# The first expert layer: input stage and routing as one stage, second biases at the head of the experts' stage

## The diff under test

For the first layer, one stage (tiles `mr_`) stands for the input and routing stages. TensorE does transposes and logits of all 8 images, then the shared expert image by image, two images interleaved; after image 0 it does the rank products, and after images 3, 4 and 5 a third of the placing products each. VectorE does the routing. What VectorE did for the shared expert is done by ScalarE (copies out of PSUM) and GpSimd (the middle product, the addition to `h`, the scaling of `s_w2`). The one-hots are built in the place of `xn`, four pairs of tiles at a time, so that a further pair waits for the products of an earlier one. The row stores are split in two. `AddB2` gets its PSUM banks from its caller and, in the first layer, runs at the head of the experts' stage in the banks of `pg` and `pl`; TensorE waits for its last addition ahead of the first expert tile. The second layer keeps its stages.

```diff
+def shared_routing_phase(nc, h, ident, m, comb, te, idcols, tocols, wcols, wd):
...
+        def _(pool):
...
+            def middle(b):
+                for f in range(FC):
+                    pool.wait_ge(l_ready, b * FC + f + 1)
+                    pool.wait_ge(g_ready, b * FC + f + 1)
+                    G.tensor_tensor(mid[b % 2][:, f], mid[b % 2][:, f], gl[b % 2][:, f], ALU.mult).then_inc(mid_ready, 1)
+
+            middle(0)
+            for b in range(B):
+                if b + 1 < B:
+                    middle(b + 1)
+                for u in range(IT):
+                    pool.wait_ge(ys_ready, b * IT + u + 1)
+                    G.tensor_tensor(h[:, b * IT + u, :], h[:, b * IT + u, :], ys[b % 2][:, u], ALU.add).then_inc(y_done, 1)
...
+            dve.wait_ge(rows_out, 16 * 2 * B)
+            dve.wait_ge(xt_ps, B)
+            for g in range(GB):
+                t = 2 * g
+                free(dve, pair_ps, g - HOTS + 1)
+                own(V.tensor_tensor(hot_t(g)[:, :, :, 0], count[:, 0:M].unsqueeze(1).unsqueeze(1).to_broadcast([TS, 2, K, M]),
+                                    tile_f[:, t:t + 2].unsqueeze(3).to_broadcast([TS, 2, K, M]), ALU.is_equal))
+                V.tensor_tensor(hot_p(g), count[:].unsqueeze(1).unsqueeze(1).to_broadcast([TS, 2, K, ETILE]),
+                                part_f[:, t:t + 2].unsqueeze(3).to_broadcast([TS, 2, K, ETILE]), ALU.is_equal)
...
+        def _(pe):
...
+            def first_layer(b):
+                for f in range(FC):
+                    n = b * FC + f
+                    free(pe, g_ready, n - 1)
+                    for c in range(KC):
+                        last = mm(pa[:, n % 2, 0:SP], w1[:, c, FS + f * P:FS + f * P + P], xT[:, c, b], start=c == 0, stop=c == KC - 1)
+                    last.then_inc(g_ps, 1)
+                    free(pe, l_ready, n - 1)
+                    for c in range(KC):
+                        last = mm(px[:, n % 2, 0:SP], w1[:, c, f * P:f * P + P], xT[:, c, b], start=c == 0, stop=c == KC - 1)
+                    last.then_inc(x_ps, 1)
...
+            for b in range(B):
                 pe.wait_ge(xn_ready, b + 1)
...
+                free(pe, xt_ready, b)
+                transpose_image(nc, pa, xn[:, b * IT:(b + 1) * IT], ident).then_inc(xt_ps, 1)
+                if b == 0:
+                    pe.wait_ge(g_in, 16)
+                else:
+                    logits(b - 1)
+            logits(B - 1)
+            pe.wait_ge(w_in, 16 * 3)
+            pe.wait_ge(w2_ready, FC)
+            first_layer(0)
+            for b in range(B):
+                if b + 1 < B:
+                    first_layer(b + 1)
+                second_layer(b)
+                if b == 0:
+                    ranks()
+                if b in (3, 4, 5):
+                    for g in range((b - 3) * HOTS, (b - 2) * HOTS):
+                        places(g)
...
+def experts_phase(nc, h, ident, m, comb, te, idcols, tocols, wcols, wd):
...
+            if m.first:
+                add_b2.load(sp)
             for r in range(R):
                 load(0, r)
...
+            if m.first:
+                add_b2.products(pe)
             transposes(0, 0)
+            if m.first:
+                pe.wait_ge(add_b2.ct_ready, add_b2.GT)
+                pe.wait_ge(add_b2.b_done, add_b2.GB)
             four_tiles(0, first=True)
...
+            if m.first:
+                add_b2.copies(act)
             copy_x(0, 0)
...
+            if m.first:
+                dve.sem_inc(add_b2.comb_ready, 1)
+                for pair in range(add_b2.GB):
+                    add_b2.add(dve, pair)
```

More of the change, by code:

```diff
@@ L713, in __init__ @@
         self.by_pick = self.picked.rearrange("(k n) d -> k n d", k=picks)
-def moe0_input_phase(nc, h, ident, m, lg):
+def shared_routing_phase(nc, h, ident, m, comb, te, idcols, tocols, wcols, wd):
     FC = FS // P
-    E = m.E
-    with Phase(nc, "mi0") as ph:
+    E, K, M, C = m.E, m.K, m.M, m.C
+    PAIR = 2 * K * ETILE
+    SPLIT = TS // 16 * 16
+    with Phase(nc, "mr") as ph:
         sb, sem = ph.sb, ph.sem
-        xn, xT = [sb(f"xn{q}", [TS, IT, D]) for q in range(2)], [sb(f"xT{q}", [P, KC, SP]) for q in range(2)]
+        xn, xT = sb("xn", [TS, NT, D]), sb("xT", [P, KC, B, SP])
         gw = sb("gw", [P, KC, E])
@@ L726, in moe0_input_phase @@
         cols = sb("cols", [P, 3, FC])
-        gl, mid = sb("gl", [P, FC, SP]), sb("mid", [P, FC, SP])
+        gl, mid = [sb(f"gl{q}", [P, FC, SP]) for q in range(2)], [sb(f"mid{q}", [P, FC, SP]) for q in range(2)]
+        ys = [sb(f"ys{q}", [TS, IT, D]) for q in range(2)]
         norm = Norm(ph)
[L729 to L732, removed]
@@ L733, in moe0_input_phase @@
-        g_ps, x_ps, g_ready, mid_ready, y_ps, y_done = (sem(n) for n in (
-            "g_ps", "x_ps", "g_ready", "mid_ready", "y_ps", "y_done"))
-        stored = [sem(f"stored{q}") for q in range(2)]
-        block = ph.block()
+        lg, work, tmp = sb("lg", [TS, NT, E]), sb("work", [TS, NT, E]), sb("tmp", [TS, NT, E])
+        oh = sb("oh", [TS, K, NT, E])
+        sel, top, wts = sb("sel", [TS, NT]), sb("top", [TS, NT, K]), sb("wts", [TS, NT, K])
+        ex, ssum = sb("ex", [TS, NT, K]), sb("ssum", [TS, 2, NT])
@@ new lines, in shared_routing_phase @@
+        mask, cum = sb("mask", [TS, NT, E]), [sb("cum0", [TS, NT, E]), sb("cum1", [TS, NT, E])]
+        rank, slot = sb("rank", [TS, NT, E]), sb("slot", [TS, NT, K])
+        tile_f, part_f, tile_i = sb("tile_f", [TS, NT, K]), sb("part_f", [TS, NT, K]), sb("tile_i", [TS, NT, K], I32)
+        lost, past = sb("lost", [ETILE, M]), [sb(f"past{k}", [ETILE, M]) for k in range(K - 1)]
+        place, token = sb("place", [ETILE, M]), sb("token", [ETILE, M])
+        zero = sb("zero", [B, D])
+        count, tok = sb("count", [TS, ETILE]), sb("tok", [TS, NT, K])
@@ new lines, in shared_routing_phase @@
+        e5, ti = sb("e5", [TS, 5, E]), sb("ti", [TS, E], I32)
+        tef, cmp = sb("tef", [1, M]), sb("cmp", [1, M, E])
+        desc, real, padslot = sb("desc", [TS, E]), sb("real", [TS, NT]), sb("padslot", [TS, NT, K])
+        iot = sb("iot", [1, M])
+        tri, ones = sb("tri", [TS, TS]), sb("ones", [TS, TS])
+        pa, px = ph.ps("pa", 2), ph.ps("px", 2)
+        plog, prank = ph.ps("plog"), ph.ps("prank")
+        py = [ph.ps(f"py{q}") for q in range(2)]
+        pid, pc = plog[:, 0, 0:2 * M], prank[0:TS, 0, BANK - E:BANK]
@@ new lines, in shared_routing_phase @@
+        g_in, w_in, c_in, wd_in, own_v = (sem(n) for n in ("g_in", "w_in", "c_in", "wd_in", "own_v"))
+        xn_ready, xt_ps, xt_ready, lg_ps, rows_out = (sem(n) for n in ("xn_ready", "xt_ps", "xt_ready", "lg_ps", "rows_out"))
+        w2_ready, g_ps, x_ps, g_ready, l_ready, mid_ready, y_ps, ys_ready, y_done = (sem(n) for n in (
+            "w2_ready", "g_ps", "x_ps", "g_ready", "l_ready", "mid_ready", "y_ps", "ys_ready", "y_done"))
+        ones_set, zeroed, cleared, mask_ready, lg_shift, ex_ready, rank_ps, hot_ready, pair_ps = (sem(n) for n in (
+            "ones_set", "zeroed", "cleared", "mask_ready", "lg_shift", "ex_ready", "rank_ps", "hot_ready", "pair_ps"))
@@ new lines, in shared_routing_phase, with hot_p, hot_t, per_tile @@
+        block = ph.block()
+        GB, HOTS = NT // 2, NT * D // (2 * PAIR)
+        xn_flat = xn[:].rearrange("p t d -> p (t d)")
+        def hot_p(g):
+            o = g % HOTS * 2 * PAIR
+            return xn_flat[:, o:o + PAIR].rearrange("p (t k e) -> p t k e", t=2, k=K)
+        def hot_t(g):
+            o = g % HOTS * 2 * PAIR + PAIR
+            return xn_flat[:, o:o + PAIR].rearrange("p (t k z m) -> p t k z m", t=2, k=K, z=2)
+        def per_tile(v):
+            return v.unsqueeze(1).to_broadcast([TS, NT, E])
@@ L738, in _, with per_expert @@
+        def per_expert(v):
+            return v.unsqueeze(2).to_broadcast([TS, NT, E])
         @block.sync
         def _(sp):
-            for dst, name in ((gw, "gate"), (w1, "s_w1"), (w2, "s_w2"), (cols, "s_cols")):
+            sp.dma_start(gw[:], m.A["gate"]).then_inc(g_in, 16)
+            for dst, name in ((w1, "s_w1"), (w2, "s_w2"), (cols, "s_cols")):
                 sp.dma_start(dst[:], m.A[name]).then_inc(w_in, 16)
[L742 to L746, removed]
@@ L747, in _ @@
-            for q in range(2):
-                sp.wait_ge(stored[q], 16 * (B // 2))
+            for dst, name in ((desc, "desc"), (real, "real"), (padslot, "padslot"), (iot, "tile_no"), (tri, "tri"),
+                              (count, "count"), (tok, "tok")):
+                sp.dma_start(dst[:], m.A[name]).then_inc(c_in, 16)
+            for b in range(B):
+                sp.wait_ge(xn_ready, b + 1)
+                for rows in (slice(0, SPLIT), slice(SPLIT, TS)):
+                    sp.dma_start(m.rows[b * IT:(b + 1) * IT].rearrange("t p d -> p t d")[rows],
+                                 xn[rows, b * IT:(b + 1) * IT]).then_inc(rows_out, 16)
@@ new lines, in _ @@
+            sp.dma_start(wd[:], m.A["down"]).then_inc(wd_in, 16)
```

(204 more changed lines are left out.)

31 lines of the change are left out of this document (9 added, 22 removed).

## The computation

```python
logits = xt @ gate_w.T
scores = jax.nn.softmax(logits, axis=-1)
topk_w, topk_idx = jax.lax.top_k(scores, TOPK)
topk_w = topk_w / (jnp.sum(topk_w, axis=-1, keepdims=True) + 1e-20)
comb = jnp.zeros((T, E), xt.dtype).at[jnp.arange(T)[:, None], topk_idx].add(topk_w)
h = jnp.einsum('td,efd->etf', xt, fc1_w) + fc1_b[:, None, :]
xh, g = (h[..., :F], h[..., F:])
a = jax.nn.gelu(g, approximate=False) * xh * geglu_mult[:, None, :]
yexp = jnp.einsum('etf,edf->etd', a, fc2_w) + fc2_b[:, None, :]
y = jnp.einsum('etd,te->td', yexp, comb)
hs = xt @ s_fc1_w.T + s_fc1_b
xs, gs = (hs[..., :FS], hs[..., FS:])
as_ = jax.nn.gelu(gs, approximate=False) * xs * s_geglu_mult
ys = as_ @ s_fc2_w.T + s_fc2_b
return (y + ys).reshape(s, b, d)
```

## Where the time went without the edit

| What | Before |
|---|---|
| Median of 3 runs | 1849.57 us |
| Profiled execution, own time | 1853.7 us |
| Its span | 1851.9 us |
| Granted TensorE clock, mean of the span | 0.866 |
| Input stage, first to last work | 318.0 to 443.0 us |
| Routing stage with second biases, first VectorE work to last | 449.7 to 546.8 us |
| Experts' stage, first work and first product with weights | 547.75 and 557.69 us |
| Transposes of one image, copied by ScalarE (`mi_xT`) | 600 ns each |

### Its profile

One profiled execution on the slowest core, in us unless ns is written; L12 is line 12 of the kernel. 1 busy time (PEld: TensorE's weight loads), 2 busy tenths in 40 slices (PEclk: granted clock), 3 DMA queues, 4 the chain that ended last, 5 costly groups with the idle time before them and its releaser, 6 DMA issues. The chain is left out here.

```text
span 1851.9 us, 38305 instructions
## 1 busy us (share of the span) xinstructions
PE 1357.4 (73%) x13394; PEld 1157.5 (63%) x13395; DVE 1063.2 (57%) x3369; ACT 645.8 (35%) x1598; POOL 592.8 (32%) x619
## 2 busy tenths in 40 slices
PE   0439687895579999197956356999964269999983
PEld 0439564774459999186745245777654159999982
DVE  8991444334723433382399934777535946666656
ACT  0001232211304444033767344666412034444430
POOL 5450000000616776214500021111102166777760
PEclk9999998898559999598988777999855589999995
DMA  1000001002017887751156685544103217878846
GB/s 50 1 1 2 18 1 35 23 18 95 1 39 233 256 261 216 157 152 37 50 227 259 256 267 178 164 150 154 37 4 144 91 60 249 256 258 258 240 139 228
DMA packets 126295, 243.72 MB, mean 132 GB/s; under 512 B 21888, under 2 KB 95128, under 8 KB 123858
## 3 DMA queue, kind: packets, MB, share of 16 engines
q1 hardware_dynamic: 110426, 211.54, 35.7%
q0 software_dynamic: 15360, 29.54, 4.4%
q10 hardware_dynamic: 376, 0.88, 0.1%
HBM read 184.22 MB, written 70.11 MB: 137 GB/s over the span
## 5 line engine op out<-in xcount | busy, mean ns | idle before, releaser
L1273 POOL DMA_INDIRECT ex_xg<-moe_rows,moe_idcols x160 | 171.9, 1075 | 90.9 <-ACT ex_y L1365 64.6
L1751 PE MATMUL bi_ps<-positions,bi_spread 64*32 64x128 f32 x4128 | 142.5, 294 | 63.0 <-ACT bi_spread L1761 47.7
L1279 POOL DMA_INDIRECT moe_picked<-ex_y,moe_tocols x160 | 162.5, 1016 | 61.4 <-issue 46.6
L1751 PEld LDWEIGHTS bi_ps<-positions,bi_spread 64*32 64x32 f32 x4128 | 122.0, 117 | 83.7 <-ACT bi_spread L1761 57.7
L1308 PE MATMUL ex_pg<-ex_xT,ex_w 128*128 128x128 f32 x1280 | 171.4, 278 | 0.0
L1308 PE MATMUL ex_pl<-ex_xT,ex_w 128*128 128x128 f32 x1280 | 170.8, 277 | 0.0
L1320 PE MATMUL ex_py<-moe_wd,ex_mid 128*128 x640 | 164.8, 380 | 1.2 <-DVE ex_mid L1412 0.7
L1308 PEld LDWEIGHTS ex_pg<-ex_xT,ex_w 128*128 128x128 f32 x1280 | 158.2, 194 | 0.1
L1308 PEld LDWEIGHTS ex_pl<-ex_xT,ex_w 128*128 128x128 f32 x1280 | 157.5, 194 | 0.0
L2180 ACT ACTIVATE a_pr<-a_sc,a_nm 128x257 f32<-128x257 f32 x256 | 115.5, 500 | 100.0 <-DVE a_nm L2136 99.8
L412 PE MATMUL s_ps<-s_x,s_q 64*64 64x32 f32 x1024 | 66.4, 311 | 105.0 <-DVEq L360 103.7
(11 more groups left out here) (362 smaller groups left out, 2778.1 us busy)
## 6 DMA issues: line engine op xcount, KB each, us to landing
ex_w<-in_m_w SPq DMA_DIRECT2D x160, 515.0 KB, 4.6
a_bt<-attn_bias SPq DMA_DIRECT2D x64, 516.0 KB, 5.9
attn_bias<-bi_T SPq DMA_DIRECT2D x14, 2322.0 KB, 8.2
out_yg<-moe_picked SPq DMA_DIRECT2D x32, 256.0 KB, 4.2
pj_yg<-moe_picked SPq DMA_DIRECT2D x24, 240.0 KB, 5.8
moe_wd<-in_m_down SPq DMA_DIRECT2D x1, 3840.0 KB, 11.7
ex_xg<-moe_rows,moe_idcols POOLq DMA_INDIRECT x160, 4.7
moe_picked<-ex_y,moe_tocols POOLq DMA_INDIRECT x160, 4.1
```

What stands on the lines that cost most here:

```text
L1273: nc.gpsimd.indirect_dma_start(xg[t % R][:], None, m.table, bass.IndirectOffsetOnAxis(idcols[:, t:t + 1], 0), bounds_check=m.NTOK - 1, oob ...
L1279: nc.gpsimd.indirect_dma_start(m.picked, bass.IndirectOffsetOnAxis(tocols[:, t:t + 1], 0), y[t % RY][:], None, bounds_check=m.K * m.NTOK - ...
L1751: last = nc.tensor.matmul(ps[s % 4][g * MB:(g + 1) * MB, i // 3, (i % 3) * NBK:(i % 3 + 1) * NBK], spread[s % 2][rw, c, i], pos[rw, table, ...
```

## On the chip

The edit saved 3.2% of the run time.

| | Before | After |
|---|---|---|
| Median of 4 runs | 1849.09 us (1848.44 to 1851.83) | 1790.61 us (1786.48 to 1797.05) |
| Ratio | | 0.9684, 95% interval 0.9653 to 0.9716 |
| Profiled execution, own time | 1853.7 us | 1791.99 us |
| Its span | 1851.9 us | 1790.2 us |
| Granted TensorE clock, mean | 0.866 | 0.869 |

The kernel became 58 us faster. The last line is the one to read: from the first transposes to the first product of an expert tile the profiled execution is 62.6 us shorter. What lies ahead of the stretch and behind it does the same work; in these two executions it was 1.7 us shorter ahead (328.71 and 326.98) and 2.7 us longer behind (1294.2 and 1296.9).

A forecast was written before the change was run, and what follows sets the result against it. TensorE was taken to set the input stage's pace, with routing and second biases in line behind. Savings of 6.5, 27, 1.5, 20 and 10 us, less 6 added, gave 59 us faster: 1790 us, range 1772 to 1808.

The forecast's parts named there:

- The wait for constants: Routing stage before the change: TensorE almost idle while constants come; 6.5 us were to leave the path.
- The VectorE chain less its rank products: Routing on VectorE, 28.5 us before, was to run under the shared expert's products; 27 us off the path.
- The last routing columns: End of the routing work before the experts' stage; 1.5 us were to leave the path.
- The placing products: One-hots and their 72 products: one-hots hide, products remain, an estimated 22 us with ramps instead of 41.6; 20 saved.
- The biases: Second biases at the experts' stage head: still about 25 us, but covering the 10.9 us of incoming data; 10 saved.
- the prediction's better case: Clock stays full through the placing products and the second biases: up to 17 us more saved.
- Transposes and logits with less overlap: Head of the merged stage: some overlap lost, with round trips through ScalarE; an estimated 6 us added.
- The step that GpSimd keeps up: Shared expert: GpSimd's seven pieces per image, a like product taking 0.92 us, fit an image of 13.7 us.
- The way to a slower kernel: Mixed stage holds TensorE at half clock, doubling 95 us of shared products, ending near 1885 us; chance of slower 0.03.

## Looking back

### Why the prediction was right, and where its terms were off

The prediction was 1790 us; 1790.61 were measured. **The main cause of the gain is that VectorE's routing work now runs under the shared expert's products.** With TensorE made to wait for the routing chain and the first third of the one-hots, and the rest of the change left in place, the stretch from the first transposes to the first expert product grew from 166.36 to 208.11 us, and the time from 0.968 to 0.991 of that of the kernel before. That is 42 of the 62.6 us by which the change shortened the stretch; some 10 of the 42 are one-hots, which the list below counts with the placing products. The way to the number was right, its closeness is in part luck: one term was 5.5 us too small, the others differ by up to 1.6, and the whole kernel gained 4 us less by the medians than the stretch did.

Term by term, as the prediction put them, with what the traces show:

- The wait for constants, 6.5 us off the path: 6.7 (443.0 to 449.7 us before; after, the constants are asked for during the statistics, and when the chain starts VectorE waits for TensorE's logits, not for them).
- The VectorE chain less its rank products, 27 us: 28.5 before, and the rank products take 1.3 us after (369.75 to 371.04), so 27.2. The last routing columns, 1.5: 1.6.
- The placing products, 22 instead of 41.6 us with their one-hots, 20 saved: this is the mis-sized term. They took 3 x 5.36 = 16.1 us at clock 1.00, and 25.5 were saved. The prediction had allowed for ramps at half clock around them; there were none. With 72 more of them in one row TensorE kept clock 1.00 and 223 ns for each, so short rows are not what saved them from a fall: begun at 1.00, they stayed there. Before, they began behind a wait, at 0.50, and stayed there too, about 430 ns each. That the clock at their start decides is read from these two cases; it was not tried by itself.
- The biases, 25 us as before but over the start of the experts' stage, 10 saved: 8.4. Before, 25.4 + 10.9 us; after, 2.36 of barrier, 24.2 at 0.50 but for the first transposes, and 1.35 to the first expert product. With the biases put back behind the last image the stretch was 6.3 us longer. There they began at 1.00 and were at 0.50 from 4.5 us after their start (467.99 to 472.5), with no gap ahead of them and 0.44 us of idle time among their transposes. So the prediction's better case, a clock that stays up under the placing products and the biases, came true for the first and not for the second.
- Transposes and logits with less overlap, 6 added: 6.7. Input work before took 114.3 us (328.71 to 443.0); after, transposes and logits take 21.7 and the shared products 99.3 (116.7 us less the ranks' 1.3 and the placing products' 16.1). The size was right for another reason than the one given. It was not round trips through ScalarE: TensorE was busy for 20.96 of the 21.74 us, but at 0.50 all through. Between the shared products the transposes and logits of one image took 1.32 us at 1.00, in the row of all images 2.58 us at 0.50. One image before, then one after (busy us and instructions of PE, PEld, DVE, ACT, POOL; granted clock, DMA share, GB/s):

```profile
340.54:341.86 1.32, 1.32 (x19) 1.32 (x18) 0.49 (x1) 0.60 (x1) 0.00 (x0) 1.00 0.14 48
```

```profile
331.46:334.04 2.58, 2.58 (x20) 2.58 (x20) 2.25 (x7) 0.60 (x1) 0.00 (x0) 0.50 0.86 268
```

The terms add up to 6.7 + 27.2 + 25.5 + 1.6 + 8.4 - 6.7 = 62.7 us, which is the stretch. The whole kernel gained 58.5 us by the medians and 61.7 by the two profiled spans. Of the two spans, the part ahead of the stretch was 1.7 us shorter after and the part behind it 2.7 longer. The changed kernel's runs differ by 10 us among themselves, and whether the rest of the difference is a late effect of the change stays open.

The step that GpSimd keeps up held: its seven pieces, four middle products and three additions to `h`, take 5.7 us of an image's 12.1. The way to a slower kernel, half clock under all shared products, did not come about: only the first 3.6 us of them ran at 0.50, and the 113.1 us behind, with the rank and placing products between, at 1.00.

The Trainium skill, page "TensorE: Matmul & The Clock Gate", Part 4, says that the full clock does not engage for TensorE's transpose mode. The row of transposes and logits, at 0.50 for 21.74 us, does not contradict it, but two thirds of that time go to the logits (1.69 of 2.58 us per image), which are ordinary products, and before the change the same transposes ran at 1.00 between the shared products. The Trainium skill, page "TensorE: Matmul & The Clock Gate", Part 1, says that activity releases the throttle; here, in the second biases of the changed kernel, a TensorE busy for 20.70 of 20.70 us stayed at 0.50, so a busy row of the profile alone is no sign of a full clock. Why the clock stays down in these two stages stays open.

### What to carry to other kernels

A serial chain on one engine, under a stage in which another engine is the limit, costs nothing as long as its last result is wanted later than it is ready; look for independent work (here the shared expert) to put it under, and read the idle times of the chain's engine to see that it has slack. When products are moved, read at which granted clock they ran and what stood ahead of them: the placing products, at half clock behind a wait, ran at full clock behind the shared ones, while the biases fell to half clock there too, so it takes a run to tell which. Work that does not hold the clock is best put where something else has to be waited for anyway.

### What the runs showed of the hardware

VectorE and GpSimd slowed each other. The one-hots' multiplication (86 x 384, both inputs in SBUF, the on-chip memory) in the changed kernel, under GpSimd's work, and then in the kernel in which the first four pairs were built while GpSimd did nothing (count, busy us, mean ns):

```profile
L909 DVE TENSOR_TENSOR mr_xn<-mr_xn,mr_wts 86x384 f32<-86x384 f32 x12 | 10.9, 905 | 0.0
```

```profile
L909 DVE TENSOR_TENSOR mr_xn<-mr_xn,mr_wts 86x384 f32<-86x384 f32 x4 | 2.2, 549 | 0.0
```

The same instruction takes 905 ns in the mean against 549, and single ones take 1.08 us beside a GpSimd product (389.63 us). In the changed kernel too it took 0.55 us while GpSimd was idle and TensorE busy (410.55 us), so the difference goes with GpSimd. GpSimd's middle product took 0.73 us where VectorE was idle and up to 1.46 us beside VectorE's one-hots. The Trainium skill, page "SBUF — State Buffer", section "SBUF: two separate sides", says that the two engines share a port pair, which a GpSimd instruction that reads SBUF, or a VectorE instruction with two SBUF inputs, holds for its whole length while the other waits; these numbers agree. It cost nothing here, since VectorE had slack.

The 86-row placing products ran at either clock: at 0.50 for 22.4 us where they began behind a wait, at 1.00 for 21.4 us where they began behind shared products. The second biases, 24 transposes and then 24 products with 16 rows, begun at 1.00 directly behind the last image, fell to 0.50 under the first of the products, with TensorE busy during the fall and 0.44 us of idle time among the transposes ahead of it.
